# A wide-and-deep recommender on one core: lower weight halves kept in DRAM, batch units of 256, 384, 384, 512, 512

**Profiler page.** The page is one execution under the profiler, slowest core; times in us unless marked ns, Lnnn a source line. Parts: engine busy times, 40 slices in busy tenths (PEclk is TensorE's granted clock), DMA queues, the critical chain, the costliest instruction groups (busy, mean ns, idle before and its releaser), DMA issues.

```text
span 693.8 us, 8801 instructions
## 1 busy us (share of the span) xinstructions
PE 611.0 (88%) x3200; PEld 525.4 (76%) x3200; DVE 361.9 (52%) x464; ACT 259.6 (37%) x370; POOL 468.7 (68%) x427
## 2 busy tenths in 40 slices
PE   0296899999697994689999999799999999999997
PEld 0296899999696873568888788688888788778885
DVE  6335577777455442156545556355564474382243
ACT  4022455646244221036243533244253432171333
POOL 6777777886777877767777778777777788600000
PEclk9998999999988997879999999999999999999999
DMA  7344465665452532324434243334314353314000
GB/s 238 108 144 115 149 176 179 201 203 162 124 205 56 170 89 60 85 80 110 119 85 146 72 155 116 84 115 144 113 25 146 113 144 112 114 44 139 30 1 0
DMA packets 35115, 81.04 MB, mean 117 GB/s; under 512 B 8923, under 2 KB 9655, under 8 KB 35086
## 3 DMA queue, kind: packets, MB, share of 16 engines
q1 hardware_dynamic: 21764, 66.99, 30.2%
q0 software_dynamic: 13312, 13.66, 8.8%
q10 hardware_dynamic: 10, 0.01, 0.0%
HBM read 80.62 MB, written 0.01 MB: 116 GB/s over the span
## 4 chain that ended last, share of the span: by engine, by line
POOL 66%; issue 19%; PE 11%; DMA 2%; DVE 1%; POOLq 0%; ACT 0%; SPq 0%; DVEq 0%
POOL rows L241 66%; PE bank L529 3%; PE bank L531 3%; PE bank L530 3%; DMA rows<-emb,idx 1%; DMA rows<-emb,idx_now 1%; PE bank L540 0%; PE bank L539 0%; PE bank L545 0%; DMA par<-params 0%; POOLq L100 0%; DVE turned L427 0%; ACT last_x L286 0%; DVE h_f L458 0%; DVE wide L412 0%
## 5 line engine op out<-in xcount | busy, mean ns | idle before, releaser
L241 POOL DMA_INDIRECT rows<-emb,idx x208 | 236.1, 1135 | 65.6 <-issue 63.1
L241 POOL DMA_INDIRECT rows<-emb,idx_now x208 | 230.1, 1106 | 64.6 <-issue 62.5
L529 PE MATMUL bank<-x_h,w_h 128*128 128x512 f32 (+1 forms) x520 | 186.6, 359 | 35.9 <-DVE x_l L432 35.0
L402 DVE TENSOR_TENSOR w_l<-w_in,w_h 128x1024 fp32r<-128x1024 f32 x125 | 150.0, 1222 | 119.8 <-ACT w_h L275 118.8
L530 PE MATMUL bank<-x_l,w_h 128*128 128x512 f32 (+1 forms) x520 | 185.0, 356 | 0.0
L531 PE MATMUL bank<-x_h,w_l 128*128 128x512 f32 (+1 forms) x520 | 184.7, 355 | 0.0
L275 ACT CAST w_h<-w_in 128x1024 fp32r<-128x1024 f32 x125 | 128.0, 1048 | 132.7 <-PE bank L531 132.0
L529 PEld LDWEIGHTS bank<-x_h,w_h 128*128 128x128 f32 x520 | 102.6, 197 | 52.0 <-issue 33.1
L529 PE MATMUL bank<-even_h,w_h 128*128 128x512 f32 (+1 forms) x310 | 109.7, 354 | 5.5 <-DVE w_l L402 5.4
L531 PEld LDWEIGHTS bank<-x_h,w_l 128*128 128x128 f32 x520 | 102.4, 197 | 12.9
L530 PEld LDWEIGHTS bank<-x_l,w_h 128*128 128x128 f32 x520 | 102.6, 197 | 12.5
(11 more groups left out here) (71 smaller groups left out, 515.0 us busy)
## 6 DMA issues: line engine op xcount, KB each, us to landing
w_in<-w0e SPq DMA_DIRECT2D x65, 512.0 KB, 4.6
w_in<-w SPq DMA_DIRECT2D x60, 512.0 KB, 3.9
rows<-emb,idx POOLq DMA_INDIRECT x208, 3.1
rows<-emb,idx_now POOLq DMA_INDIRECT x208, 2.7
h_f<-w SPq DMA_DIRECT2D x1, 512.0 KB, 6.0
h_f<-w0n SPq DMA_DIRECT2D x1, 308.0 KB
num_in<-num_t SPq DMA_DIRECT2D x3, 90.0 KB, 4.6
cat_in<-cat SPq DMA_DIRECT2D x1, 208.0 KB, 2.5
```

The lines of the kernel that those rows point to most:

```text
L241: pool.indirect_dma_start(rows[q][:, c, :], None, emb, bass.IndirectOffsetOnAxis(ap=at, axis=0)).then_inc(rows_here[q], 16)
L402: nc.vector.tensor_tensor(w_l[:, s, :], w_in[:, s, :], raw(w_h[:, s, :]), ALU.subtract).then_inc(w_split, 1)
L529: nc.tensor.matmul(dst, wh[:, cols], xh, start=False, stop=False)
```

**Timings so far.**

- time, median of 3 runs: 697.6 us (696.54 to 698.01)
- span of the profiled execution: 693.8 us
- TensorE busy (matmuls): 611.0 us, 88%
- VectorE busy: 361.9 us, 52%
- ScalarE busy: 259.6 us, 37%
- GpSimd busy: 468.7 us, 68%
- w_l subtractions on VectorE: 125, mean 1222 ns, 150.0 us
- gathers: 416, 466.2 us busy, 125.6 us of issue between them
- weight stream (q1): 66.99 MB, 30.2% of 16 DMA engines
- gathered rows (q0): 13.66 MB, 8.8% of 16 DMA engines

**Computes.**

```python
x = jnp.concatenate([numerical_features, emb_flat], axis=1)      # 2048 x (13 + 26 * 64)
linear_out = jax.nn.relu(x @ w_wide + b_wide)
h = x
for w, b in ((w0, b0), (w1, b1), (w2, b2), (w3, b3)):            # widths 1024, 1024, 512, 256
    h = jax.nn.relu(h @ w + b)
return jax.nn.sigmoid(h @ w4 + b4 + linear_out)
```

**Change tried.** In unit one the lower halves are computed as before, in two instructions of 512 elements each, and each tile's lower half is stored in a DRAM scratch of 25 tiles. In units two to five VectorE computes no lower half of these weights; SyncE loads it from the scratch into the slot of w_l, behind the upper tile's load. The units are 256, 384, 384, 512 and 512 columns, and a tile's slot is now counted on through the units. No engine loops any more, so the index copies are gone. The subtraction of x_l is made in two instructions, too.

```diff
-UNITS = [256, 256, 512, 512, 512]
+UNITS = [256, 384, 384, 512, 512]
 UNIT = max(UNITS)
-SHORT = 2
...
-    if isinstance(u, int):
-        return sum(UNITS[:u]) // size
-    return u * (UNIT // size) - (UNIT * SHORT - sum(UNITS[:SHORT])) // size
-def after(u, n, size):
-    return before(u, size) + n // size
-def each_unit(eng, body):
-    for u in range(SHORT):
-        body(u, UNITS[u], UNITS[u + 1])
-    with eng.Fori(SHORT, len(UNITS) - 1) as u:
-        body(u, UNIT, UNIT)
-    body(len(UNITS) - 1, UNITS[-1], 0)
-def slot(kt):
-    return kt % WS if kt < STREAM - 1 else 1
-def in_slot(kt):
-    same = [k for k in range(STREAM) if slot(k) == slot(kt)]
-    return same.index(kt) + 1, len(same)
-def before_in_slot(kt):
-    same = [k for k in range(STREAM) if slot(k) == slot(kt)]
-    return same[same.index(kt) - 1], kt == same[0]
-def build(nc, num_t, cat, emb, w0e, w0n, w1, w2, w3, params, out):
+    return sum(UNITS[:u]) // size
+def after(u, size):
+    return sum(UNITS[:u + 1]) // size
+def each_unit(body):
+    for u, n in enumerate(UNITS):
+        body(u, n, UNITS[u + 1] if u + 1 < len(UNITS) else 0)
+def slot(u, kt):
+    return (STREAM * u + kt) % WS
+def loads(u, kt):
+    return (STREAM * u + kt) // WS + 1
+def lo_loads(u, kt):
+    return sum(g % WS == slot(u, kt) for g in range(STREAM, STREAM * u + kt + 1))
+def earlier(u, kt):
+    return divmod(STREAM * u + kt - WS, STREAM)
...
+        lo_here = [sem(f"lo_here{s}") for s in range(WS)]
+        lo_stored = [sem(f"lo_stored{s}") for s in range(WS)]
...
             def stream(u, n, n_next):
                 for kt in range(STREAM):
-                    earlier, last_unit = before_in_slot(kt)
-                    if not (last_unit and isinstance(u, int) and u == 0):
-                        sp.wait_ge(w_split, STREAM * (u - last_unit) + earlier + 1)
-                    to = w_in[:, slot(kt), :]
+                    s = slot(u, kt)
+                    if STREAM * u + kt >= WS:
+                        u0, kt0 = earlier(u, kt)
+                        if u0 == 0:
+                            sp.wait_ge(w_split, kt0 + 1)
+                            sp.dma_start(lo_kept[kt0], raw(w_l[:, s, :])).then_inc(lo_stored[s], 16)
+                        else:
+                            sp.wait_ge(w_hi, STREAM * u0 + kt0 + 1)
+                    to = w_in[:, s, :]
                     if kt < ST1:
                         src = w0e[kt]
                     elif kt < ST2:
...
                     else:
                         to = to.rearrange("p (k n) -> p k n", k=2)
                         src = w2.rearrange("(j k p) n -> j p k n", k=2, p=P)[kt - ST2]
-                    sp.dma_start(to, src).then_inc(w_here[slot(kt)], 16)
+                    sp.dma_start(to, src).then_inc(w_here[s], 16)
+                    if u > 0:
+                        if u0 == 0:
+                            sp.wait_ge(lo_stored[s], 16 * loads(u0, kt0))
+                        wait_used(sp, u0, kt0)
+                        sp.dma_start(raw(w_l[:, s, :]), lo_kept[kt]).then_inc(lo_here[s], 16)
                     if n_next and kt == ST1:
                         sp.wait_ge(num_split, u + 1)
-                        sp.dma_start(num_in[:, 0:n_next], num_t[:, bass.ds(after(u, n, 1), n_next)]).then_inc(num_here, 16)
-            each_unit(sp, stream)
+                        sp.dma_start(num_in[:, 0:n_next], num_t[:, before(u + 1, 1):before(u + 1, 1) + n_next]).then_inc(num_here, 16)
+            each_unit(stream)
...
-            def gather(u, n, index, index_last):
+            def gather(u, n, n_next):
+                b, b6 = before(u, BLK), before(u, 2 * BLK)
                 for q in range(Q):
-                    if isinstance(u, int) and u == 0:
+                    if u == 0:
                         pool.wait_ge(idx_ready, min(q, 1) + 1)
                     else:
                         pool.wait_ge(rows_turned, Q * u + q + 1 - Q)
-                        pool.sem_inc(rows_free, 1)
                     for c in range(n // BLK if q < QF else n // (2 * BLK)):
-                        at = index(q, c) if q < QF else index_last(c)
+                        at = q * C0 + b + c if q < QF else QF * C0 + b6 + c
                         pool.indirect_dma_start(
-                            rows[q][:, c, :], None, emb, bass.IndirectOffsetOnAxis(ap=at, axis=0)).then_inc(rows_here[q], 16)
-            def unit(u, n, n_next):
-                b, b6 = before(u, BLK), before(u, 2 * BLK)
-                if isinstance(u, int):
-                    gather(u, n, lambda q, c: idx[:, q * C0 + b + c:q * C0 + b + c + 1],
-                           lambda c: idx[:, QF * C0 + b6 + c:QF * C0 + b6 + c + 1])
-                    return
-                nb, nb6 = n // BLK, n // (2 * BLK)
-                for q in range(Q):
-                    pool.wait_ge(rows_here[q], 16 * (b if q < QF else b6))
-                pool.tensor_copy(idx_now[:, 0:QF * nb].rearrange("p (q c) -> p q c", q=QF),
-                                 idx[:, 0:QF * C0].rearrange("p (q c) -> p q c", q=QF)[:, :, bass.ds(b, nb)])
-                pool.tensor_copy(idx_now[:, QF * nb:QF * nb + nb6],
-                                 idx[:, QF * C0:QF * C0 + C6][:, bass.ds(b6, nb6)]).then_inc(idx_copied, 1)
-                pool.wait_ge(idx_copied, u + 1 - SHORT)
-                gather(u, n, lambda q, c: idx_now[:, q * nb + c:q * nb + c + 1],
-                       lambda c: idx_now[:, QF * nb + c:QF * nb + c + 1])
-            each_unit(pool, unit)
+                            rows[q][:, c, :], None, emb,
+                            bass.IndirectOffsetOnAxis(ap=idx[:, at:at + 1], axis=0)).then_inc(rows_here[q], 16)
+            each_unit(gather)
...
             def split_w(u, kt):
+                s = slot(u, kt)
+                act.wait_ge(w_here[s], 16 * loads(u, kt))
+                if STREAM * u + kt >= WS:
+                    wait_used(act, *earlier(u, kt))
                 nc.scalar.copy(w_h[:, s, :], w_in[:, s, :]).then_inc(w_hi, 1)
...
-            def split_w(u, kt):
-                s = slot(kt)
-                dve.wait_ge(w_hi, STREAM * u + kt + 1)
-                nc.vector.tensor_tensor(w_l[:, s, :], w_in[:, s, :], raw(w_h[:, s, :]), ALU.subtract).then_inc(w_split, 1)
+            def split_w(kt):
+                s = slot(0, kt)
+                dve.wait_ge(w_hi, kt + 1)
+                if kt >= WS:
+                    dve.wait_ge(lo_stored[s], 16 * loads(0, kt - WS))
+                for half in range(2):
+                    of = slice(half * D0 // 2, (half + 1) * D0 // 2)
+                    last = nc.vector.tensor_tensor(w_l[:, s, of], w_in[:, s, of], raw(w_h[:, s, of]), ALU.subtract)
+                last.then_inc(w_split, 1)
...
-                    nc.vector.tensor_tensor(x_l[:, q % XS, :, 0:n], turned[:, :, 0:n], raw(x_h[:, q % XS, :, 0:n]),
-                                            ALU.subtract).then_inc(x_split, 1)
+                    for b in range(2):
+                        last = nc.vector.tensor_tensor(x_l[:, q % XS, b, 0:n], turned[:, b, 0:n], raw(x_h[:, q % XS, b, 0:n]),
+                                                       ALU.subtract)
+                    last.then_inc(x_split, 1)
...
             def unit(u, n, n_next):
+                first = u == 0
                 for q in range(XS, Q):
-                    split_w(u, 2 * q)
-                    split_w(u, 2 * q + 1)
+                    if first:
+                        split_w(2 * q)
+                        split_w(2 * q + 1)
                     split_x(u, n, q)
-                split_w(u, 2 * Q)
+                if first:
+                    split_w(2 * Q)
                 evacuate(u, n, 0)
-                split_w(u, 2 * Q + 1)
+                if first:
+                    split_w(2 * Q + 1)
                 dve.wait_ge(wide_hi, u + 1)
                 nc.vector.tensor_tensor(wide_l[:, 0:n], wide[:, 0:n], raw(wide_h[:, 0:n]), ALU.subtract).then_inc(wide_split, 1)
-                for kt in range(2 * Q + 2, ST2 - 1):
-                    split_w(u, kt)
+                if first:
+                    for kt in range(2 * Q + 2, ST2 - 1):
+                        split_w(kt)
                 if n_next:
                     start_unit(u + 1, n_next)
-                for kt in range(ST2 - 1, STREAM - 2):
-                    split_w(u, kt)
+                if first:
+                    for kt in range(ST2 - 1, STREAM - 2):
+                        split_w(kt)
                 evacuate(u, n, 1)
-                for kt in range(STREAM - 2, STREAM):
-                    split_w(u, kt)
+                if first:
+                    for kt in range(STREAM - 2, STREAM):
+                        split_w(kt)
                 if n_next:
-                    split_w(u + 1, 0)
                     split_x(u + 1, n_next, 1)
...
-                if n_next:
-                    split_w(u + 1, 1)
...
-                if n_next:
```

(135 more changed lines are left out.)

**Predicted.** GpSimd's gathers were taken to bound the kernel before, TensorE the later units after: second unit's rows at 188 us, then 65 + 110 + 146 + 146 us, 655 us, plus 4 us from span to time: 660 us, range 643 to 683 us.

**Outcome.** Faster: a run takes 6.8% less time than it did.

The changed kernel takes 650.45 us (median of 4 runs, 649.42 to 651.5) where the kernel before took 697.81 us beside it: ratio 0.932, with a 95% interval of 0.930 to 0.934. Forecast were 660 us and a range of 643 to 683 us.

What follows compares the result with a forecast made beforehand.

Steps and rivals of the forecast that it cites:

- The limit before: Kernel before: a unit of 512 takes 150.3 us, GpSimd's pace for 104 gathers; TensorE, busy 146.1 of 150 us, is hardly faster.
- The order of the work: After the second unit's last rows land, units of 384, 512 and 512 follow at TensorE's pace, 110 + 146 + 146 us.
- The DMA engines as a risk: Added stores and weight loads: the engines move no more than 240 GB/s, the strongest way to a slower kernel; slower 0.06.
- The price put on this risk: At no more than 240 GB/s, unit one takes 117 us, a unit of 384 takes 126 us, the kernel 705 us.
- The cause of the faster gathers: Later units: each loses 25 w_l subtractions at 0.5 us, 12 us in all; a gather takes 1.31 us, not 1.44.
- The second unit's landing: Arrival of the second unit's last rows: its 78 gathers end 102 us after unit one's, at 188 us.
- a term read wrongly: Unit one's gathers end at about 86 us, called half of the way to the second unit's landing at 157.8 us.
- What follows that landing: TensorE's work after the second unit's last rows land: 65 us left of that unit, then 110 + 146 + 146 us.
- The first term: Rest of the second unit, of 384, after its last rows land: 65 us, from some 87 us for a unit of 512.
- The distance from the span to the time: Whole kernel: measured times stand 4 us above the profiled span, so 655 us becomes 660 us.

**Why the kernel became faster, and what the prediction had right and wrong.**

The main cause of the 47 us (697.8 to 650.5 us) is the pace of the gathers. Before, GpSimd issued 416 indirect gathers in 466.2 us of busy time plus 130 us between them, the last rows arrived at 606.8 us, and 87 us of TensorE's work followed. Of the 466.2 us, 75 us lay above 416 times 0.94 us, a gather's time with nothing in its way, and 65 of these 75 us fell on gathers that met a VectorE subtraction for w_l or x_l: a gather stands until the subtraction it met is over. The change leaves 15 us above that floor. That the subtractions did it by being there is shown by a run that put 100 needless ones of the same size back: the gathers went from 406.1 to 438.1 us and the kernel from 650.5 to 668.1 us, with every lower half still loaded from DRAM. On TensorE the gain shows as 31.3 us less of idle time and 12.8 us less of busy time, the latter at a mean granted clock of 0.988 instead of 0.965.

| what of the change was in the kernel | time, us | gathers' busy time, us |
|---|---|---|
| nothing | 696.3 to 697.8 | 466.2 |
| new units and unrolled program | 685.2 | 464.0 |
| halved subtractions | 668.5 | 430.4 |
| halves, units, unrolled | 664.5 | 438.4 |
| scratch, units, unrolled | 656.2 | 418.5 |
| scratch, halves, unrolled | 658.6 | 407.1 |
| all | 650.5 | 406.1 |

The two levers overlap: without the scratch the halves bring 21 us (685.2 to 664.5) and with it 6; without the halves the scratch brings 29 us (685.2 to 656.2) and with them 14. The unit sizes and the unrolling bring 12 us by themselves. The runs stand beside the kernel before on two chips (696.25 and 696.88 us there), so differences of two or three microseconds between them mean nothing.

What was right:

- The limit before. GpSimd's gathers set the end, and once they are freed TensorE does: its share of the chain that ended last went from 11% to 72%, and it is busy without a gap from 174 to 642 us.
- The order of the work. The second unit's last rows are the last ones that TensorE waits for; those of the third, fourth and fifth units come early enough.
- The DMA engines as a risk that does not come true, but for one delay of some 4 us, told below. They would have had to move no more than 240 GB/s. They moved up to 341 GB/s in a slice, 290 GB/s from 125 to 174 us, and unit one, which stores 13 MB beside its loads, ended at 124.9 us, earlier than before (126.9 us). The weights took longer to land, 6.6 us instead of 4.6 for a first-layer tile, within the slack of the slots. The reserve was thin, though: with a second unit of 256 columns they were 96% busy and that unit took 94 us instead of 85. The price put on this risk, a kernel at 705 us, was wrong: at 117 us for unit one, 126 for a unit of 384 and TensorE's 146 for one of 512 the sum is 661 us, as a wider unit loads no more weights.

What was wrong:

- The cause of the faster gathers was put down to the scratch alone, at 0.5 us for each of the 25 w_l subtractions that a later unit loses; the halving was left out of the sum. The needless subtractions cost 0.32 us each. Between the two kernels without halves, 464.0 and 418.5 us, it is 0.46 us each: so the estimate was a fair one for whole subtractions beside whole ones for x_l, but the kernel was given the halved subtractions as well, and they alone were worth 28 us on the kernel before.
- The second unit's landing was put at 188 us and came at 174.4. Of the 13.6 us, 10 were a term read wrongly: unit one's gathers were taken to end at half of the second unit's landing, 79 us, and then set at 86; the trace of before has their last rows transposed at 78.0 us, and the kernel after at 75.7. Of the other 3.3 us, 1.4 are the gathers' pace: the unit's 78 took 100.6 us, 1.29 us each, where 1.31 was assumed (12 us taken off a unit's 150.3 would have given 1.33). For the rest, unit one's last rows were transposed 4.0 us after their gather ended, and the second unit's 2.1 us after.
- What follows that landing was put at 467 us (65, 110, 146 and 146) and took 475.3 us: 72.7 us to the second unit's logit, then 112.2, 145.2 and 145.3. The first term was too small, as it was scaled from a landing for which TensorE had less left to do. In the changed kernel it stood for 7.1 us just before, as the sixth group's rows took 6.8 us to land (2.8 to 3.9 us at the ends of units before), so at 173.65 us, 0.8 us ahead of the landing, it had three tiles of the first layer still to do. In the last unit of the kernel before, it was at this point 8.2 us ahead of the landing (598.58 us). The added DMA traffic made those rows late. With it and these units VectorE got the sixth group's rows 4.8 to 5.9 us after their last gather had ended (three kernels, DMA engines 83 to 89% busy from 125 to 174 us), and without it 1.5 us after (two kernels, 46 to 52%). That stretch in the changed kernel, and in the one without the scratch but with halves and new units:

```profile
125.00:174.00 49.00, 39.96 (x228) 39.32 (x228) 12.73 (x21) 15.86 (x17) 37.35 (x39) 0.96 0.89 290
```

```profile
125.00:174.00 49.00, 41.93 (x233) 41.19 (x231) 22.13 (x36) 12.51 (x14) 38.64 (x35) 0.97 0.52 143
```

- The unrolling was given no price. In the loop GpSimd waited for all rows and copied indices ahead of each iteration, 3.7 and 4.4 us between two gathers; without it, at nearly the same pace, the last rows came 8.7 us earlier.
- The distance from the span to the time was put at 4 us; the median of the runs stands 0.8 us above the profiled span. Both compare the span of one execution with the median of others; within one execution the time is 1.8 us above the span (651.5 and 649.7 us).

Two of the misses, 13.6 us too late and 8.3 us too early, largely cancelled, which was luck; the forecast of 660 us was 9.5 us too high.

One thing looks odd in the table: halving all real subtractions at the new units gained 26 us of gathers (464.0 to 438.4), and yet the halved w_l subtractions cost GpSimd as much as 100 whole needless ones, with x_l halved in both (438.4 and 438.1 us). The traces explain most of it. With the halves, gathers that met w_l subtractions lost some 32 us, and 12 of these fell on six gathers of 2.51 to 3.65 us, each of which stood until four halves in a row were over. Each needless subtraction waits for the one before; there no gather took more than 1.99 us, and those that met needless or w_l subtractions lost some 30 us. So the six long ones took back about what the halving had freed. What is left open is why a gather gets in between two halves in most cases and not in these.

**What to carry to other kernels.**

Where GpSimd issues many small indirect DMAs and sets the pace, look at the gathers' durations one by one: if they jump between a floor (0.94 us here) and values that end a fixed time after a VectorE instruction does, cut the VectorE instructions with two SBUF inputs into shorter ones first. It changed two statements here and brought 28 of the 47 us. Then look for shortened ones that follow each other without a break, as four in a row held a gather like one long one. Removing the instructions by a DRAM copy brought 14 us more, on top of halves, new units and the unrolled program, for 66 MB of additional traffic. Before trading an engine's work for DMA traffic, divide the bytes of a stage by its duration: at 264 GB/s TensorE saw nothing of it, at 331 GB/s a stage grew by 10 us.

**What the runs showed of the hardware.**

- A gather of 128 rows takes 0.94 us on GpSimd, plus 0.30 us to the next. One that begins during a VectorE subtraction of two SBUF tensors ends 0.81 to 0.82 us after that subtraction does. Where two subtractions of 1024 elements or four of 512 ran without a break, it could stand through all of them: 2.52 us in the kernel before, 3.65 us with halved subtractions in every unit. VectorE's transposes (one input) had next to no part in the lost time, 0.1 us in the kernel before, though one of 1024 elements lasts 1.24 us, as long as a subtraction.
- Two subtractions of 512 elements take 1.29 us back to back where one of 1024 takes 1.23, so halving costs 0.06 us and opens a gap in which most gathers, though not all, can go on.
- The DMA engines moved 331 GB/s at 96% busy over 95 us, with loads, stores and gathers mixed; "DMA: Bandwidth & Descriptors" of the Trainium skill, section "Specifications", puts the limit of a core's HBM traffic at about 358 GB/s, which this rate stays below.
